# A twelve-layer kernel: stacks loaded two groups ahead by fewer copies, clearing moved, value products between the units, exponential products in two halves

**Profile.** One profiled execution on the slowest core, in us unless ns is written; L12 is line 12 of the kernel. 1 busy time (PEld: TensorE's weight loads), 2 busy tenths in 40 slices (PEclk: granted clock), 3 DMA queues, 4 the chain that ended last, 5 costly groups with the idle time before them and its releaser, 6 DMA issues. The chain is left out here.

```text
span 3915.1 us, 43442 instructions
## 1 busy us (share of the span) xinstructions
PE 2939.1 (75%) x15328; PEld 1642.7 (42%) x15328; DVE 2237.4 (57%) x5802; ACT 1519.8 (39%) x2292; POOL 848.0 (22%) x684
## 2 busy tenths in 40 slices
PE   5877798999998777766557577659658857677777
PEld 3777742333332677754222323437225522222223
DVE  4788765666666888824634343124553346565663
ACT  3544454555554654432133234223222223333334
POOL 1566500000000565535000000343014160000000
PEclk7988999999999988888677778779778866676668
DMA  4000000000000000021111110231012121111010
GB/s 145 1 1 1 1 22 1 1 0 1 0 1 12 1 1 1 1 74 39 40 22 16 23 13 14 76 113 43 8 58 59 34 48 21 18 13 13 13 14 17
DMA packets 76361, 96.00 MB, mean 25 GB/s; under 512 B 24318, under 2 KB 59947, under 8 KB 74116
## 3 DMA queue, kind: packets, MB, share of 16 engines
q1 hardware_dynamic: 69044, 81.19, 8.8%
q0 software_dynamic: 7104, 12.05, 1.0%
HBM read 73.44 MB, written 32.35 MB: 27 GB/s over the span
## 5 line engine op out<-in xcount | busy, mean ns | idle before, releaser
L2183 PE MATMUL banks<-sq,pr_e 128*128 128x128 f32 x4096 | 523.8, 296 | 170.8 <-DVE pr_e L2385 170.8
L2183 PEld LDWEIGHTS banks<-sq,pr_e 128*128 128x128 f32 x4096 | 518.8, 212 | 176.9 <-issue 176.9
L2311 POOL TENSOR_TENSOR pr_pair<-pr_sims 128x1024 f32<-128x1024 f32 x256 | 481.0, 1910 | 351.0 <-DVE pr_e L2385 350.3
L891 PE MATMUL banks<-as_stack 72*128 72x512 bf16 (+3 forms) x768 | 289.9, 418 | 309.3 <-DMA as_stack<-pieces_k 206.6
L1197 DVE TENSOR_REDUCE as_mx<-banks 128x1 f32<-128x512 f32 (+3 forms) x512 | 290.2, 586 | 330.5 <-PE banks L894 255.3
L2277 ACT ACTIVATE banks<-pr_pair,pr_shift 128x1024 f32<-128x1024 f32 x256 | 283.3, 1114 | 328.5 <-DVE pr_e L2385 273.7
L578 ACT ACTIVATE a_e<-banks,a_shift,a_length 128x1024 f32<-128x1024 f32 x256 | 294.4, 1200 | 250.3 <-PE banks L450 250.3
L2385 DVE SCALAR_TENSOR_TENSOR pr_e<-pr_pair,pr_best,banks 128x1024 f32<-128x1024 f32 x256 | 317.9, 1272 | 46.6 <-ACT banks L2277 44.5
L1092 ACT ACTIVATE as_e<-as_clipped 128x1024 f32<-128x1024 f32 (+7 forms) x256 | 171.4, 680 | 326.6 <-DVE as_clipped L1262 326.5
L891 PEld LDWEIGHTS banks<-as_stack 72*128 72x128 bf16 x768 | 83.6, 111 | 504.0 <-DVE as_mx L1197 192.6
L1092 ACT ACTIVATE as_e<-banks 128x1024 f32<-128x1024 f32 (+7 forms) x256 | 160.8, 649 | 327.3 <-PE banks L928 326.0
(11 more groups left out here) (372 smaller groups left out, 4779.4 us busy)
## 6 DMA issues: line engine op xcount, KB each, us to landing
as_stack<-pieces_q SPq DMA_DIRECT2D x144, 64.0 KB
as_stack<-pieces_k SPq DMA_DIRECT2D x144, 64.0 KB
m_w<-m_w SPq DMA_DIRECT2D x4, 2048.0 KB
m_back<-m_got SPq DMA_DIRECT2D x24, 256.0 KB, 4.3
m_w<-m_w SPq DMA_DIRECT2D x4, 1504.0 KB
m_sent<-m_empty SPq DMA_DIRECT2D x2, 2535.0 KB, 29.0
m_w<-m_w SPq DMA_DIRECT2D x2, 1664.0 KB
m_sent<-m_empty SPq DMA_DIRECT2D x2, 1560.0 KB, 12.8
```

The costliest lines, as they stand in the source:

```text
L891: mm = nc.tensor.matmul(k.bank[:, 4 + n % 2, 0:hi - lo], stack[0:TERMS * DH, u, q_of, g, t * P:end], stack[0:TERMS * DH, u, k_of, g, lo:hi ...
L2183: mm = nc.tensor.matmul(k.bank[:, 4 + ec // 4, (ec % 4) * P:(ec % 4 + 1) * P], e[:, u, h, ec * P:(ec + 1) * P], diag[:, u, h, :], start=h ...
L2311: g.tensor_tensor(pair[:, h % RING], a, b, ALU.add).then_inc(s("pairs"), 1)
```

**Starting point.**

| | before |
|---|---|
| time, median of 3 runs | 3907.64 us (3900.96 to 3909.58) |
| profiled execution | 3916.86 us, span 3915.1 us |
| TensorE products busy | 2939.1 us, 75% |
| VectorE busy | 2237.4 us, 57% |
| ScalarE busy | 1519.8 us, 39% |
| GpSimd busy | 848.0 us, 22% |

**Computes.**

```python
q, k, v = split(x @ w_qkv.T)                 # 16 heads of 8
# attn1: q = rope(rms_norm(q, w_q)), k = rope(rms_norm(k, w_k))
attn = einsum('bhqd,bhkd->bhqk', q, k) * 8 ** -0.5
attn = where(causal, attn, -inf)
# attn1: p = softmax(attn)
# attn3: a = clip(attn, -100, 100); e = exp(a - max(a)); p = e / (sum(e) + 1e-6) + 1e-8; p = p / sum(p)
out = einsum('bhqk,bhkd->bhqd', p, v) @ w_proj.T
x = x + out
```

**Patch.**

- The copies that clear six tables in DRAM are issued in the first attention instead of the load of the input.
- The stack of a group is loaded by 6 copies instead of 18. The order of the q and k rows in DRAM is changed (by permuting the weights, the rotation matrix and the rope table), so that one row of a copy is 8 KB; the q rows are broadcast threefold. There are three stacks instead of two, and group `li + 2` is loaded when group `li` begins. The semaphore is split by parity of the group. The rows of the maxima stand at 72 instead of 96, and GpSimd clears less.
- The products of the values stand between the units instead of behind them, and ScalarE copies them in quarters there.
- The products of exponentials and values of the key tiles 0 to 3 (`mix`) are given in two halves of 512 query columns, the first two slots ahead of the second.
- Two buffers of `attn3` are laid over `sq` and `std`.

```diff
@@ -209,11 +209,6 @@
             sp.dma_start(k.gate1[:, 0:P], k.dram["centre"]).then_inc(loaded, 16)
             sp.dma_start(k.wg2[:], k.dram["m2_wg"]).then_inc(loaded, 16)
             sp.dma_start(k.gate2[:, 0:P], k.dram["centre"]).then_inc(loaded, 16)
-            for r in range(2):
-                sp.dma_start(k.m1_sent[r], k.dram["m1_empty"]).then_inc(k.sem("emptied"), 16)
-                sp.dma_start(k.m1_got[r], k.dram["m1_zero"]).then_inc(k.sem("emptied"), 16)
-            for r in range(2):
-                sp.dma_start(k.m2_sent[r], k.dram["m2_empty"]).then_inc(k.sem("emptied"), 16)
 
         @block.vector
...
@@ -386,6 +381,11 @@
                 sp.dma_start(scale[:], d["a0_scale"]).then_inc(s("scale_loaded"), 16)
                 sp.dma_start(w_in[:].rearrange("p z m -> p (z m)"), d["a0_win"]).then_inc(s("win_loaded"), 16)
                 sp.dma_start(w_out[:].rearrange("p a m -> p (a m)"), d["a0_wout"]).then_inc(s("wout_loaded"), 16)
+                for r in range(2):
+                    sp.dma_start(k.m1_sent[r], k.dram["m1_empty"]).then_inc(k.sem("emptied"), 16)
+                    sp.dma_start(k.m1_got[r], k.dram["m1_zero"]).then_inc(k.sem("emptied"), 16)
+                for r in range(2):
+                    sp.dma_start(k.m2_sent[r], k.dram["m2_empty"]).then_inc(k.sem("emptied"), 16)
 
             @block.tensor
...
 TERMS = PIECES * PIECES
-MAXROW = 96
...
-    KL = 16 * 2 * TERMS
+    KL = 16 * 2 * PIECES
+    STACKS = 3
...
         rden = k.sb(ctx, "as_rden", [P, JT, HG, 1])
-        stack = k.sb(ctx, "as_stack", [P, 2, 2, HG, T], BF16)
...
@@ -799,21 +800,27 @@
                     for n in range(lo, hi):
                         z, c = UNIT[n]
                         sp.wait_ge(s("pieces"), u0 + n + 1)
-                        sp.dma_start(k.pieces[z][:, :, c * CH:(c + 1) * CH].rearrange("a p t -> p a t"), piece[:, n % 2])\
+                        b, half = divmod(c, NC // B)
+                        sp.dma_start(k.pieces[z][b, :, :, half * CH:(half + 1) * CH].rearrange("a p t -> p a t"), piece[:, n % 2])\
                             .then_inc(s(f"pieces_stored_{n % 2}"), 16)
                     for par in range(2):
                         sp.wait_ge(s(f"pieces_stored_{par}"), 8 * (u0 + hi))
 
-                def load_stack(li, u):
+                def load_stack(li):
+                    u = li % STACKS
                     grp, b = li % GROUPS, li // GROUPS
-                    for term in range(TERMS):
-                        for z, p in ((q_of, term // PIECES), (k_of, term % PIECES)):
-                            view = k.pieces[z][p].rearrange("(q g r) t -> q r g t", q=GROUPS, g=HG)
-                            sp.dma_start(stack[term * DH:(term + 1) * DH, u, z],
-                                         view[ds(grp, 1), :, :, ds(b * T, T)].rearrange("a r g t -> (a r) g t"))\
-                                .then_inc(s("stack_loaded"), 16)
-
-                def move_max(li, u):
+                    rows = slice(grp * P // GROUPS, (grp + 1) * P // GROUPS)
+                    for a in range(PIECES):
+                        lo = a * PIECES * DH
+                        one = k.pieces[q_of][b, a, rows].rearrange("(r g) t -> r (g t)", g=HG).unsqueeze(0)
+                        sp.dma_start(stack[lo:lo + PIECES * DH, u, q_of].rearrange("p g t -> p (g t)"),
+                                     one.broadcast_to([PIECES, DH, HG * T])).then_inc(s(f"stack_loaded_{li % 2}"), 16)
+                        each = k.pieces[k_of][b, :, rows].rearrange("a (r g) t -> a r (g t)", g=HG)
+                        sp.dma_start(stack[lo:lo + PIECES * DH, u, k_of].rearrange("p g t -> p (g t)"), each)\
+                            .then_inc(s(f"stack_loaded_{li % 2}"), 16)
+
+                def move_max(li):
+                    u = li % STACKS
                     sp.wait_ge(s("mpieces"), li + i0 + 1)
                     sp.dma_start(k.maxima.rearrange("a (n i) -> n a i", i=P), mpiece[:]).then_inc(s("max_stored"), 16)
                     sp.wait_ge(s("max_stored"), 16 * (li + i0) + 16)
@@ -821,17 +828,18 @@
                         .then_inc(s("max_loaded"), 16)
 
                 def step(li, u, first=False, last=False):
+                    if li + 2 < STEPS8:
+                        sp.wait_ge(s("mixed"), (li + i0) * JT)
+                        load_stack(li + 2)
                     if not last:
-                        sp.wait_ge(s("mixed"), (li + i0) * JT)
-                        load_stack(li + 1, 1 - u)
-                    if not last:
-                        move_max(li + 1, 1 - u)
+                        move_max(li + 1)
 
                 store_pieces(0, HALF)
                 sp.wait_ge(s("stack_ready"), rep + 1)
-                load_stack(0, 0)
+                load_stack(0)
+                load_stack(1)
                 store_pieces(HALF, UNITS)
-                move_max(0, 0)
+                move_max(0)
                 drive(step)
 
...
                 for n in range(UNITS + 1):
                     if n < UNITS:
                         project(n)
+                        for t in range(n * NT // UNITS, (n + 1) * NT // UNITS):
+                            values(t)
                         if rope:
                             meansq(n)
                     if rope and n >= 1:
                         rotate(n - 1)
 
-                for t in range(NT):
-                    if t % 4 == 0 and t >= 8:
-                        pe.wait_ge(s("v_copied"), rep * NT + t - 4)
-                    mm = nc.tensor.matmul(k.bank[:, 6 + t // 4 % 2, t % 4 * P:(t % 4 + 1) * P], k.xn[:, t * P:(t + 1) * P],
-                                          w_in[:, 2, :], start=True, stop=True)
-                    mm.then_inc(s("v_made"), 1)
-
                 pe.wait_ge(s("v_copied"), (rep + 1) * NT)
                 pe.wait_ge(s("full"), u0 + UNITS)
...
 
-                def mix(li, u, j):
-
-                    if j == 0:
+                def mix(li, u, j, chunks):
+
+                    if j == 0 and chunks[0] == 0:
                         pe.wait_ge(s("v"), li + i0 + 1)
                         pe.wait_ge(s("o"), li + i0)
                         pe.wait_ge(s("added"), rep * B + li // GROUPS)
                     pe.wait_ge(s("exp"), (li + i0) * SLOTS + (j + 1) * HG)
-                    for c in range(j // 4, 2):
+                    for c in chunks:
                         lo = max(c * CH, j * P)
                         for g in range(HG):
                             mm = nc.tensor.matmul(ACC[32 * g:32 * g + 32, lo:(c + 1) * CH], v[:, u, j, 32 * g:32 * g + 32],
@@ -950,7 +959,8 @@
                                 mm = nc.tensor.matmul(ACC[32 * g:32 * g + 32, t * P:(t + 1) * P],
                                                       later[:, t, 32 * g:32 * g + 32], efloor[:, g, t * P:(t + 1) * P],
                                                       start=False, stop=True, tile_position=(0, 32 * g), skip_group_check=True)
-                    mm.then_inc(s("mixed"), 1)
+                    if chunks[-1] == 1:
+                        mm.then_inc(s("mixed"), 1)
 
                 def turn_sums(li):
...
@@ -991,9 +1001,11 @@
                             turn_sums(li - 1)
                         if not first and li % GROUPS == 0 and m == HG:
                             out_project(li // GROUPS - 1)
+                        if g == 1 and 1 <= j <= 4:
+                            mix(li, u, j - 1, (0,))
                         if g == HG - 1 and j >= 1:
-                            mix(li, u, j - 1)
-                    mix(li, u, JT - 1)
+                            mix(li, u, j - 1, (1,))
+                    mix(li, u, JT - 1, (1,))
 
                 pe.wait_ge(s("stack_ready"), rep + 1)
...
@@ -1039,6 +1051,15 @@
                     act.wait_ge(s("rest"), u0 + n + 1)
                     nc.scalar.copy(piece[:, n % 2, 1, :], rest[:, n % 2, :]).then_inc(s("middle"), 1)
 
+                def copy_values(quarter):
+                    for t in range(4 * quarter, 4 * quarter + 4):
+                        b, j = divmod(t, JT)
+                        act.wait_ge(s("v_made"), rep * NT + 4 * quarter + 4)
+                        act.wait_ge(s("v_ones"), rep + 1)
+                        nc.scalar.copy(v_all[:, b * GROUPS:(b + 1) * GROUPS, j, :, 0:DH],
+                                       k.bank[:, 6 + t // 4 % 2, t % 4 * P:(t % 4 + 1) * P]
+                                       .rearrange("p (q g r) -> p q g r", q=GROUPS, g=HG)).then_inc(s("v_copied"), 1)
+
                 for n in range(UNITS + 1):
                     if n < UNITS:
                         if rope:
@@ -1052,14 +1073,8 @@
                                                  scale=SCALE if UNIT[n][0] == 0 else 1.0).then_inc(s("full"), 1)
                     if n >= 1:
                         split(n - 1)
-                for t in range(NT):
-                    b, j = divmod(t, JT)
```

(77 more changed lines are left out.)

**Predicted.** TensorE, waiting for the stacks, was taken to bound the two small attentions. Waits 200, clock 60, start 28 and value products 5 sum to 293 us, so 3907.6 - 293 is about 3615 us, range 3565 to 3680.

**After the run.** New time over old: 0.9449, so faster.

The changed kernel takes 3693.17 us (median of 4 runs, 3682.83 to 3710.46) beside 3908.61 us for the kernel before in the same session: a ratio of 0.9449, 95% interval 0.94 to 0.9498. It is 215 us faster, where 293 us were forecast, and the time lies outside the range of 3565 to 3680 us. The profiled execution has a span of 3698.9 us, 216.2 us less than the one of before. The copies that clear the tables now stand in an attention that runs before both, where they are issued from 463.2 to 466.4 us.

What follows compares the result with a forecast made beforehand.

Steps and rivals of the forecast that it cites:

- The waits for the stack: TensorE's waits before the row scores of both small attentions, 206.6 us: three stacks loaded a group ahead return about 200 us.
- the half clock behind them: TensorE after each of the 14 waits: some 20 us at clock 0.5 goes, 4 to 5 us each, about 60 us.
- The start gives back 28 us: Program start: VectorE idles 33.04 us for gamma behind the clearing of six tables; moving the clearing returns 28 us.
- The value products between the units save 5 us net: Both attentions' preparation: the 5 us tail before the first row scores goes, 10 us, less longer queues before stores, net 5.
- The halves of the exponential products are worth 0: Exponential products in the groups: same number of instructions and length, smoothing the supply of scores, counted as 0.
- The strongest way to the other side: Prefetches collide with stores, early product halves hold TensorE, waits return as others: 3925 us; chance of slower 0.01.
- the clock term: Groups of both attentions: about 60 us back from TensorE's half clock after the 14 long waits.

**Why the prediction was wrong.**

The main cause of the 215 us is that the stack of a group is now loaded two groups ahead. With the loads put back to one group ahead, and all else of the change kept, the kernel took 3864.78 us, with 167.1 us of waits for the stack in the trace; with two groups ahead it took 3693.17 us and no such wait was left. By the ratios to the kernel before (0.9858 and 0.9449) that is 160 us of the 215.

Where the 216.2 us of the two profiled executions lie ("groups" is from the first to the last store of an attention's row maxima, "preparation" from the load of its weights to the first of these stores): the groups of both attentions are 209.9 us shorter. The distance of the loads makes 180.0 us of that and the halves of the exponential products 27.1 us, each by putting it back alone. The start of the program gives 30.8 us. The preparations cost 18.8 us (with one stack loaded there instead of two they were 17.8 us shorter), and the other stages 5.7 us. The shares of the groups come from one trace each and need not add up so well: each part moves the granted clock of the others, and executions of one kernel differ by up to 45 us.

Point by point:

- *The waits for the stack, 206.6 us in fourteen places, come back nearly whole (200 us).* Right. The time in which TensorE stands without products in the groups fell by 206.5 us, from 329.2 to 122.7 us.
- *With the long waits the half clock behind them goes too, 60 us.* This is the step that failed, and with it the larger part of the miss. TensorE's busy time in the groups changed by -7.1 and +3.7 us, 3.4 us in all, from 703.8 to 700.4 us. The wait was not what the half clock hung on: the trace before showed a wait of 19 us and then 20 us at a clock of 0.5, and I took the first for the cause of the second. The clock had fallen 1.1 us into that wait, 1.9 us after a shorter gap of 1.19 us. In the trace after, with the long wait gone, a gap of 1.17 us is followed by the same fall, and the clock is 0.5 from 1974.4 to 1991.5 us while TensorE is busy. The size was also too large: the 20 us of half clock behind the wait are the longest case of the fourteen, which last 168 us together, and not 14 times 20.
- *What the clock hangs on instead* is only partly known. With the short gap filled by six extra products per group in the first attention, its groups took 320.0 us instead of 336.9 us, at a clock of 0.88 instead of 0.83, and the kernel 3673.51 us; but the clock held in three groups and fell in later ones. With nothing filled, and only the second stack of the preparation moved, two groups kept the full clock behind gaps of 1.4 and 1.1 us. The long waits do not leave the clock alone either: put back into the changed kernel they raised TensorE's busy time by 32.1 us, to 732.5 us. Giving the exponential products whole, without these waits, raised it by 35.5 us, to 735.9 us. The kernel before, with the long waits and with whole products, was at 703.8 us. So these effects do not add, and what sets the clock in a single group stays open.
- *The start gives back 28 us.* Right: VectorE's first use of gamma moved from 42.62 to 14.71 us, 27.9 us; up to the first of the two attentions it is 30.8 us. The clearing was not moved back alone.
- *The value products between the units save 5 us net.* Wrong in sign: the two preparations became 1.5 and 17.3 us longer. The second stack, needed a whole group later, is loaded ahead of the stores of the last four units on the same queue, and the buffers of these units come free late: ScalarE waited 29.6 us in the second attention instead of 15.4 us. With that load behind the stores, the wait was 14.7 us again, and the row scores started 17.6 us earlier there and 3.4 us in the first attention. A second cost is VectorE's product that writes the selector of the maxima: it took 6.96 us and ended with GpSimd's clearing of the values, which ran beside it, and it stood ahead of the normalisation. Moved behind it, it took 1.61 us and the row scores started 8.6 us earlier. I had named the queue ahead of the stores and sized it at a few us, and had not priced the selector at all. What the value products between the units are worth by themselves was not run; were the two gains to add, the second preparation would be some 9 us shorter than before (an estimate: 17.6 + 8.6 - 17.3).
- *The halves of the exponential products are worth 0.* Wrong: given whole again the kernel took 3731.47 us, 32 to 38 us more. I counted instructions and lengths, which are the same; the granted clock is not. It was luck that this error made the miss smaller: without the halves the time would have been further from the forecast.
- *The strongest way to the other side: the prefetches collide with the stores, and all waits return as others.* The collision is there, in the preparations, and cost about 20 us; in the groups TensorE's waits did not return.

Sum in the forecast's terms, from the two traces: groups 209.9 us instead of 260, start 30.8 us instead of 28, preparations -18.8 us instead of +5, other stages -5.7 us, 216.2 us in all instead of 293. Without the clock term alone the sum would have been 3675 us, just inside the range of 3565 to 3680 us; the preparations, 24 us worse than forecast, had no room left.

**What to carry to other kernels.**

A wait for a load that every step starts too late is a safe gain: all of its length came back here. The distance of the load did it; six copies with long rows instead of eighteen, at the old distance, left 167.1 us of the 206.6 us. (The eighteen copies at the new distance were not run.) What such a wait costs in clock is not to be read off the stretch behind it: before a low clock is put down to a long wait, look when it fell, and whether a shorter gap elsewhere has the same fall behind it, and look at several steps and not at one. A prefetch that nobody needs soon belongs behind the stores that somebody waits for on the same queue.

**What the runs showed of the hardware.**

- An instruction of VectorE that writes 128x128 bf16 from 128x128 f32 took 6.96 us beside a clearing by GpSimd (6.93 us) and ended 0.1 us after it, and 1.61 us in another place, again until 0.1 us after the end of a clearing. VectorE's memsets of the same tile in the kernel before took 0.11 and 0.17 us beside a clearing of 13.74 us. The Trainium skill, SBUF — State Buffer, section "Who interferes with whom", says that VectorE and GpSimd share a pair of ports under an exclusive lock, held for a whole instruction, that a product with a scalar can take that pair, and that an instruction with at most one SBUF input and outside the 2-port modes does not. All four durations agree with that; which mode the instruction ran in is seen in no run here.
- The granted clock fell to 0.5 some 2.2 us behind a gap of 1.17 us without products, between stretches of work, and stayed there for 16.00 us in which TensorE was busy throughout. The same kind of gap was also passed at 1.00: two groups behind gaps of 1.37 and 1.08 us took 41.1 and 40.8 us. With the gap filled the clock stayed at 1.00 through some groups (40.9 us) and not through others (52.1 us, 0.73) of one execution.
- A store of a unit's pieces, issued behind the copies of two stacks on the same queue, landed 25.3 us after its issue, where the median of these stores is 2.6 us. With one stack ahead of it, ScalarE's wait for it was 14.65 us instead of 29.55 us.
- Products of the same number and shapes, in another order, ran at a mean granted clock of 0.83 or 0.75, a difference of 24 us of TensorE's busy time in one attention.
